# Layer one's low-part subtractions all on GpSimd, column sums over both low parts, r8 intermediate in PSUM

**Profile.** How to read it: one execution, slowest core, us unless ns; L and a number is a source line. 1 busy time by engine, 2 the same in 40 slices (tenths; PEclk the granted TensorE clock), 3 DMA queues, 4 the chain that set the end, 5 groups by cost and what they waited for, 6 DMA issues and landing times.

```text
span 535.9 us, 7375 instructions
## 1 busy us (share of the span) xinstructions
PE 448.5 (84%) x1892; PEld 349.6 (65%) x1892; DVE 446.7 (83%) x639; ACT 338.6 (63%) x561; POOL 270.8 (51%) x647
## 2 busy tenths in 40 slices
PE   0856989796988979799797979979698897979994
PEld 0644767585866758577575857758586675858873
DVE  6769697988979798897979988798997979797553
ACT  3595858496684848757485874849568484955350
POOL 2563754638375461936636392563738456380300
PEclk9979999999999989999999998999999999999998
DMA  8800044424143441424444142442414341210213
GB/s 331 320 1 2 0 157 158 157 84 161 79 166 141 158 158 79 157 78 157 157 151 162 79 158 78 157 157 98 167 78 166 118 157 78 80 79 41 117 79 159
DMA packets 18177, 67.78 MB, mean 126 GB/s; under 512 B 1376, under 2 KB 1760, under 8 KB 18144
## 3 DMA queue, kind: packets, MB, share of 16 engines
q1 hardware_dynamic: 9424, 33.89, 18.0%
q10 hardware_dynamic: 8720, 33.56, 15.5%
HBM read 33.88 MB, written 33.55 MB: 126 GB/s over the span
## 4 chain that ended last, share of the span: by engine, by line
DVE 49%; issue 17%; PE 15%; POOLq 6%; POOL 5%; ACT 1%; DVEq 1%
DVE r_lo L683 14%; PE ps_main L799 12%; DVE stats L638 9%; DVE x_sb L668 7%; POOLq L497 5%; DVE r L709 5%; POOL top_h L553 5%; DVE found L622 3%; DVE top L620 3%; DVE h_lo L676 2%; PE ps_fv L874 2%; POOLq L553 1%; PE ps_top L816 1%; DVE mv L645 1%; DVE sim_rest L616 1%
## 5 line engine op out<-in xcount | busy, mean ns | idle before, releaser
L429 ACT ACTIVATE r_hi<-r_f,r 128x1024 fp32r<-128x1024 f32 x64 | 70.2, 1144 | 122.2 <-POOL r_f L565 122.2
L553 POOL TENSOR_TENSOR top_h<-h_hi,h_lo 128x2 f32 x256 | 54.1, 253 | 140.0 <-issue 134.0
L799 PE MATMUL ps_main<-r_hi,w_lo 128*128 128x512 f32 x256 | 85.3, 415 | 47.2 <-DVE r_lo L683 43.9
L683 DVE SCALAR_TENSOR_TENSOR r_lo<-r_f,r,r_hi 128x1024 fp32r<-128x1024 f32 x64 | 120.6, 1925 | 0.7 <-ACT r_hi L429 0.7
L668 DVE SCALAR_TENSOR_TENSOR x_sb<-ps_main,bias,x_sb 128x1024 f32<-128x1024 f32 x64 | 81.0, 1279 | 20.7 <-PE ps_main L799 20.7
L799 PEld LDWEIGHTS ps_main<-r_hi,w_lo 128*128 128x128 f32 x256 | 46.8, 192 | 69.0 <-DVE r_lo L683 34.8
L389 ACT ACTIVATE h_f<-x_sb,neg_mr,rstd 128x1024 f32<-128x1024 f32 x64 | 78.9, 1233 | 15.2 <-POOL neg_mr L533 15.2
L438 ACT ACTIVATE r_f<-ps_main,relu_bias 128x1024 f32<-128x1024 f32 x64 | 71.3, 1114 | 27.2 <-PE ps_main L799 27.1
L565 POOL COPY r_f<-rho 128x2 f32 x256 | 43.5, 228 | 80.8 <-DVE rho L658 79.7
L638 DVE BATCH_NORM_STATS2 stats<-x_sb 128x6 f32<-128x512 f32 x128 | 81.0, 675 | 3.6 <-DMA x_sb<-x_in 3.6
L799 PE MATMUL ps_main<-r_lo,w_hi 128*128 128x512 f32 x256 | 82.6, 405 | 0.0
(11 more groups left out here) (56 smaller groups left out, 519.6 us busy)
## 6 DMA issues: line engine op xcount, KB each, us to landing
x_sb<-x_in SPq DMA_DIRECT2D x31, 1024.0 KB, 4.9
out<-x_sb ACTq DMA_DIRECT2D x31, 1024.0 KB, 4.0
x_sb<-x_in SPq DMA_DIRECT2D x2, 512.0 KB, 3.8
out<-x_sb ACTq DMA_DIRECT2D x2, 512.0 KB, 2.9
w_t<-w_t_in SPq DMA_DIRECT2D x1, 256.0 KB, 6.7
ident<-ident_in SPq DMA_DIRECT2D x1, 64.0 KB, 5.7
bias<-b_in SPq DMA_DIRECT2D x2, 1.0 KB, 6.1
```

Source lines behind the costliest of these rows:

```text
L429: nc.scalar.activation(r_hi[:, s.k % 2, c], r_f[:, e, c], ACT.Identity, bias=r8[:, g, c, e:e + 1], scale=1.0).then_inc(q["r_hi_ready"], 1)
L553: last = nc.gpsimd.tensor_tensor(top_h[:, sl, :, t:t + 1], h_hi[:, sl, :, bass.ds(v, 1)].bitcast(F32), h_lo[:, sl, :, bass.ds(v, 1)].bitca ...
L683: nc.vector.scalar_tensor_tensor(out=r_lo[:, s.k % 2, c], in0=r_f[:, s.k % 2, c], scalar=r8[:, s.k // 2 % 2, c, s.k % 2:s.k % 2 + 1], in1= ...
L799: mm = nc.tensor.matmul(ps_main[:, u * HALF:(u + 1) * HALF], w[:, c, m * P:(m + 1) * P], y[:, c, nh * HALF:(nh + 1) * HALF], start=(c == 0 ...
```

**Timings so far.**

- time, median of 3 runs: 536.0 us (535.82 to 539.67)
- span of the profiled execution: 535.9 us
- VectorE busy: 446.7 us, 83%
- TensorE busy: 448.5 us, 84%
- ScalarE, GpSimd busy: 338.6 us, 63%; 270.8 us, 51%
- share of the chain that ended last, by engine: VectorE 49%, issue 17%, TensorE 15%, GpSimd's queue 6%, GpSimd 5%
- the even step's VectorE subtraction starts at: 262.57 us, then 293.84 us
- VectorE's wait for GpSimd's gather, before line 693: 1.9 us per pair

**Computes.**

```python
h = relu(layernorm(x, axis=-1))              # x: (32, 256, 1024) f32
xr = swapaxes(h, 1, 2)                       # 1024 nodes, 256 features
fv = h.mean(axis=1)                          # column sums: decide the graph
sim = outer(fv, fv) / ||fv||**2
idx = top_k(sim, 9)[1][..., 1:]              # eight neighbours per node
A = symmetric_0_1(idx) with a diagonal of 1
h1 = relu((A / deg) @ (xr @ adj.T + b1))
h2 =      (A / deg) @ (h1 @ adj.T + b2)
out = x + swapaxes(h2, 1, 2)
```

**Patch.** GpSimd does the subtractions `h_lo = h_f - h_hi` of both halves in every step; VectorE does none. In even steps the second one stands between the scatter and the coefficients of the normalization. GpSimd's sum of the two low parts, `lo_sum`, is dropped, and the column sums of the even batch take the two low parts one after the other. `r8_raw` moves from SBUF to the PSUM bank `ps_spare`.

```diff
+        r8_raw = ps_spare[:, 0:4 * C].rearrange("p (g c e) -> p g c e", g=2, c=C)
...
-        lo_sum = sb("lo_sum", [P, N], F32R)
...
-        r8_raw = sb("r8_raw", [P, 2, C, 2])
...
 # GpSimd
                 nc.gpsimd.tensor_tensor(h_lo[:, bb % HS, c], h_f[:, bb % HS, c], h_hi[:, bb % HS, c].bitcast(F32),
-                                        ALU.subtract).then_inc(q["h_lo_pool"], 1)
-
-            def sum_low(s):
...
-                nc.gpsimd.tensor_tensor(lo_sum[:], h_lo[:, slot, 0].bitcast(F32), h_lo[:, slot, 1].bitcast(F32),
-                                        ALU.add).then_inc(q["lo_summed"], 1)
+                                        ALU.subtract).then_inc(q["h_lo_ready"], 1)
...
                 if s.k % 2 == 0:
                     low_h(s, 0)
                     scatter(s)
+                    low_h(s, 1)
                     coefficients(s)
                 else:
                     gather(s)
                     scatter(s)
+                    low_h(s, 0)
                     low_h(s, 1)
-                    sum_low(s)
                     keep_flag(s)
...
 # VectorE
-            def low_h(s, c):
...
-                nc.vector.tensor_tensor(h_lo[:, bb % HS, c], h_f[:, bb % HS, c], h_hi[:, bb % HS, c].bitcast(F32),
-                                        ALU.subtract).then_inc(q["h_lo_vec"], 1)
...
                 if s.k <= 0 and s.k % 2 == 0:
-                    low_h(s, 1)
                     fix(s)
...
                     fix(s)
-                    low_h(s, 1)
                     out_half(s, 0)
                     out_half(s, 1)
                     low_r(s, 0)
...
                     out_half(s, 0)
                     fix(s)
-                    low_h(s, 0)
                     sum_top(s)
...
 # TensorE, column sums
-                        slot, summed = (s.k + 2 + e) % HS, e == 0 and s.k >= 2
-                        lows = [lo_sum[:]] if summed else [h_lo[:, slot, c] for c in range(C)]
-                        ready = "hi", "sum" if summed else "lo"
-                        terms += [(e, ready[0] if c == 0 else "", h_hi[:, slot, c]) for c in range(C)]
-                        terms += [(e, ready[1] if n == 0 else "", y) for n, y in enumerate(lows)]
+                        slot = (s.k + 2 + e) % HS
+                        terms += [(e, "hi" if c == 0 else "", h_hi[:, slot, c]) for c in range(C)]
+                        terms += [(e, "lo" if c == 0 else "", h_lo[:, slot, c]) for c in range(C)]
...
                         elif first == "lo":
-                            pe.wait_ge(q["h_lo_vec"], s.val(1, 2 + e, 1))
-                            pe.wait_ge(q["h_lo_pool"], s.val(1, 2 + e, 1))
+                            pe.wait_ge(q["h_lo_ready"], s.val(C, 2 + e, C))
```

More of the change, by code:

```diff
@@ L171, in gnn_kernel @@
         names = """bn_done aggr_done first_steps first_ready coef_steps coef_ready h_made h_hi_ready
-        h_lo_vec h_lo_pool lo_summed fv_ready fv_copied signed
+        h_lo_ready fv_ready fv_copied signed
         top_steps idx_ready gathered top_summed top_ready bias_ready r8_steps r8_ready rest_ready
@@ L867, in step @@
                             pe.wait_ge(q["h_hi_ready"], s.val(C, 2 + e, C))
-                        elif first == "sum":
-                            pe.wait_ge(q["lo_summed"], s.pair(0))
                         elif first == "lo":
-                            pe.wait_ge(q["h_lo_vec"], s.val(1, 2 + e, 1))
-                            pe.wait_ge(q["h_lo_pool"], s.val(1, 2 + e, 1))
+                            pe.wait_ge(q["h_lo_ready"], s.val(C, 2 + e, C))
                         for nh in range(NH):
```

**Effect.** Run time went up by 2.8%.

The changed kernel took 552.97 us (550.67 to 554.04) against 536.23 us for the kernel before (536.0 ahead of the prediction, now with one run more): a ratio of 1.0277, 95% interval 1.0222 to 1.0331. It is slower by 16.7 us; the forecast was 530.5 us, and the time lies outside the range of 521 to 542 us.

A forecast was written before the change was run, and what follows sets the result against it. VectorE was taken to set the pace, hardly idling. Per pair -1.1 + 0.6 = -0.5 us, times 14 is -7 us, with 1 to 2 us given back in pipeline filling: about 530.5 us, range 521 to 542 us.

The forecast's parts named there:

- Odd step: minus 1.1 us: Odd step: the gather loses its instruction blocked by VectorE's subtraction, ends 1.1 us sooner, and what follows moves with it.
- The r8 operation from PSUM gains nothing, since the next one is held in its place: Odd step, VectorE: the r8 operation is no longer held, but `r8_rest` behind it, SBUF to SBUF, is: no gain.
- Even step: plus 0.6 us, by the new GpSimd subtraction: Even step: the `r_lo` pair waits for GpSimd's new 2.4 us subtraction, ends 0.6 us later; column sums about as late.
- Sum: minus 0.5 us per pair: Per pair of steps: -1.1 us (odd) and +0.6 us (even) give -0.5 us, times 14 is -7 us.
- Filling the pipeline: 1 to 2 us: Pipeline filling: GpSimd does two subtractions in a row there, which gives back 1 to 2 us of the gain.
- The strongest way to the other side: 543 us, by a held instruction without a turn and by late coefficients: Odd step: held VectorE, late coefficients delaying ScalarE and TensorE; pair +0.5 us, 543 us; chance of over 1% slower 0.23.

**Why the prediction was wrong.**

**The main cause, which the prediction did not have: TensorE's clock.** The changed kernel took 552.97 us against 536.23. The forecast was made up of waits and instruction times alone, and put the clock at nothing. In the steady part, from 60 to 470 us, the granted clock falls to half, 1.2 GHz, in seven of twelve pairs of steps; before the change it fell in two. A pair with a fall takes 32.9 to 33.6 us, one without 31.5 to 31.7 us. In an even step TensorE pauses twice for the two halves of `r_lo`, the low part that VectorE makes for the second product. Eight matmuls of constants per pair, put into these two pauses, kept the clock up in the whole steady part and brought the changed kernel to 542.42 us (0.6% over the kernel before instead of 2.8%), while they moved the kernel before only from 538.68 to 537.86 us. So some 10 to 12 of the 16.7 us are the clock.

**Why the clock falls more often.** TensorE used to wait 0.7 us for the gathered columns and then 1.27 to 1.66 us for the first `r_lo`. The gather now comes sooner, the first wait is gone, and the second is 1.63 to 1.92 us, because `r_lo` is still held by GpSimd's subtractions and comes at its old time. TensorE waits less in sum (43.0 against 50.0 us in 410 us), but in one place. That more of this pause can do it without anything of the change is shown on the kernel before: with two of its matmuls left out, so that the same pause was 1.7 to 2.1 us, it had five falls instead of two and took 545.99 us against 539.23. The reverse was less than half as strong: two matmuls of constants in the changed kernel's first pause, 1.20 to 1.28 us then, left five falls, which cost their pairs 1.2 to 1.7 us each, and 548.83 us. So the length of the first pause is a part of the cause and not all of it. The second pause, 1.7 to 1.8 us in all of these kernels where the clock had not fallen yet, has its part, since filling both pauses left no fall. The length of the first does not order the pairs of one kernel: of those of the kernel before, the two that fell had the shortest first pauses, 1.27 and 1.28 us. Behind each of the falls that came after a first pause under 1.7 us stands a second pause of 1.79 to 1.81 us, but pauses as long passed without a fall too. What exactly decides over a single pair stays open. That it was the earlier gather that lengthened the pause is read from the two traces; no run takes back the odd step's subtraction or the move to PSUM alone.

**"Odd step: minus 1.1 us."** The forecast was that GpSimd's gather of the eight columns loses the one instruction that VectorE's subtraction blocked, ends 1.1 us sooner, and that all behind it moves with it. The blocked instruction did vanish (mean 253 ns before, 197 ns now). But the gather took 2.79 us instead of 3.51, 0.7 less and not 1.1, with 0.28 us of waiting for issue inside it, and what follows did not move with it: GpSimd's scatter now began 0.52 us behind the gather, an idle time put down to issue, where it had followed at once. So from the write of `idx`, the indices of the eight, GpSimd's next subtraction started after 6.06 us instead of 6.19, and the odd step's `r_lo` pair ended after 15.4 us instead of 15.7. The odd step gained 0.3 us: this term of the sum was too large by 0.8.

**"The r8 operation from PSUM gains nothing, since the next one is held in its place."** This step was right. The small VectorE operation whose source moved to PSUM is no longer held while GpSimd works, and the one behind it, which reads and writes SBUF, is: 0.16 us instead of 1.77 for the first, 2.14 us instead of 0.17 for the second. The Trainium skill, SBUF — State Buffer, section "Who interferes with whom", has VectorE and GpSimd share a port pair that one of them holds for a whole instruction, and leaves out VectorE instructions with at most one SBUF input outside the two-port modes. The trace agrees with it, the PSUM source being the one that was not held.

**"Even step: plus 0.6 us, by the new GpSimd subtraction."** The forecast was that VectorE's `r_lo` pair waits for that subtraction and ends 0.6 us later, while the column sums come out about as late as before. The size was near by luck, the path wrong. From the end of the odd `r_lo` to the search for the top eight it takes 9.43 us instead of 8.99. But the even `r_lo` pair was only held for 0.7 us, inside the 1.2 us that VectorE had been freed of, and ended 8.95 us behind the odd one, as before (8.97). And with this subtraction put back on VectorE alone the kernel took 552.74 us, the same. What bounds the stretch is TensorE: the rest of the second product and then the column sums, now 16 matmuls instead of 14, 3.72 us instead of 3.26 from their start to that of the product behind them (305.32 to 309.04, and 295.24 to 298.50 before). Their copy ended 9.30 us behind the odd `r_lo` instead of 8.85. The chain of the changed kernel in that stretch:

```profile
297.42 3.55 DVE r_lo L665
...
301.01 4.47 PE ps_main L778 x18
305.48 3.72 PE ps_fv L848 x16
```

Before the change TensorE's path was already level with VectorE's: the copy of the column sums ended at 299.72 us, VectorE's `r_lo` at 299.77. The prediction had VectorE alone set the pace; it did not. So the 1.2 us taken off VectorE in the even step bought nothing, and the stretch grew by 0.44 us, as much as two more matmuls take; no run has the change with the old 14 matmuls.

**"Sum: minus 0.5 us per pair."** Minus 0.3 and plus 0.44 give plus 0.1; the pairs without a fall grew by 0.2 us (31.52 against 31.32 us in the mean of twelve pairs, with the pauses of both kernels filled). Over 13 pairs that is 2.6 us.

**"Filling the pipeline: 1 to 2 us."** The direction was right; it cost 3 us (3.35 us at the second write of `relu_bias`, the bias of the first layer's relu, and 2.6 us with the pauses of both kernels filled). The top eight of the first batches were found at 32.8 us instead of 29.6, as GpSimd now does both subtractions of every batch from the start; with the even steps' ones on VectorE the first write of `relu_bias` came at 37.8 us instead of 39.3 (before: 36.6).

**"The strongest way to the other side: 543 us, by a held instruction without a turn and by late coefficients."** Half of this happened, and it cost nothing. The coefficients of the normalization did come 2 us later (ready 20.0 us after the write of `relu_bias` instead of 18.0) and held ScalarE for 1.5 us at most, but no wait of a matmul between 60 and 470 us is for ScalarE; and the held VectorE operation got its turn behind the first of the two GpSimd subtractions. The longer hold was real but showed only in another kernel: with a useless VectorE subtraction put where the odd one had stood, the small VectorE operation `r_rest` was held for 6.3 us in five of twelve pairs, over three GpSimd subtractions in the one looked at, and the kernel took 573.45 us. That the forecast's other side also ended above 536 us is no support for it: its 543 us came from this path, the measured 552.97 from the clock.

**What to carry to other kernels.**

Before taking work off one engine, follow both paths that meet at the next join: here, at the search for the top eight, VectorE and TensorE arrived within 0.1 us of each other, and relief of VectorE alone could not be cashed. Where TensorE pauses, ask of each change not only whether its waits shrink in sum but where they end up; read the granted clock in stretches of a microsecond, and try matmuls of constants in the pauses, which made no pair of these kernels longer and gave the changed one 10.5 us back. An operand moved out of SBUF frees only its own instruction; look at the form of the one behind it.

**What the runs showed of the hardware that was not expected.**

The clock fell to 1.2 GHz though no pause was longer than 1.92 us and about 1.6 us of matmuls stood between the two pauses (297.64 to 299.28 us in the changed kernel); in the kernel before, half a microsecond more of pause, by two matmuls fewer, took it from two falls to five. A small VectorE instruction that meets GpSimd's work does not always get its turn at the next boundary between GpSimd instructions: it got through after the first of two subtractions in a row in the changed kernel (2.14 us), and only after the third in the kernel with the useless subtraction (6.35 us).
